# In-degrees counted by one-hot products ahead of the node stage, rows of 512 floats scattered, node stage reordered

**Profiler page.** How to read it: one execution, slowest core, us unless ns; L and a number is a source line. 1 busy time by engine, 2 the same in 40 slices (tenths; PEclk the granted TensorE clock), 3 DMA queues, 4 the chain that set the end, 5 groups by cost and what they waited for, 6 DMA issues and landing times.

```text
span 3535.8 us, 36714 instructions
## 1 busy us (share of the span) xinstructions
PE 2858.3 (81%) x11661; PEld 2003.1 (57%) x11661; DVE 1880.7 (53%) x3646; ACT 1071.5 (30%) x1703; POOL 1233.3 (35%) x945
## 2 busy tenths in 40 slices
PE   4666665666662899949999999999999999999998
PEld 2445444454441566626666666666666666666666
DVE  2664444554631667765555555555555555555552
ACT  1343344443431222222222222222222222222222
POOL 0355655556651232261222222232222222222321
PEclk7888888887886999979999999999999999999999
DMA  9333333323323666620111101001111111010000
GB/s 375 95 59 67 68 67 67 58 57 67 68 47 63 162 175 176 180 73 12 36 35 36 35 24 35 24 23 35 35 35 35 35 35 31 28 35 21 26 24 24
DMA packets 155019, 227.90 MB, mean 64 GB/s; under 512 B 53582, under 2 KB 53710, under 8 KB 154800
## 3 DMA queue, kind: packets, MB, share of 16 engines
q1 hardware_dynamic: 103472, 185.22, 18.4%
q0 software_dynamic: 51456, 41.69, 6.5%
HBM read 143.55 MB, written 83.06 MB: 64 GB/s over the span
## 4 chain that ended last, share of the span: by engine, by line
PE 46%; DVE 7%; issue 2%; ACT 0%; DVEq 0%
PE bank L80 11%; PE bank L82 10%; PE bank L81 10%; PE bank L1506 8%; PE bank L1498 2%; PE bank L1490 1%; PE bank L1429 1%; DVE w_v L1753 1%; DVE gates L1713 1%; DVE z L1765 1%; PE bank L1480 0%; DVE rest L1718 0%; DVE zn_lo L1668 0%; DVE place L1709 0%; DVE parts L1717 0%
## 5 line engine op out<-in xcount | busy, mean ns | idle before, releaser
L1398 POOL TENSOR_TENSOR halves<-hid,halves 128x500 fp32r<-128x500 f32 x160 | 200.3, 1252 | 930.8 <-ACT halves L1616 930.8
L80 PE MATMUL bank<-xn_lo,ph_hi 125*128 125x512 f32 x320 | 147.6, 461 | 303.3 <-POOL ph_lo L545 303.3
L80 PE MATMUL bank<-w_lo,halves 128*125 128x512 f32 (+1 forms) x720 | 344.7, 479 | 0.0
L1760 DVE TENSOR_TENSOR hid<-hid,bank 128x500 f32<-128x500 f32 x160 | 107.9, 674 | 424.5 <-PE bank L1490 424.5
L1616 ACT ACTIVATE halves<-hid 128x500 fp32r<-128x500 f32 x160 | 99.3, 621 | 702.5 <-DVE hid L1760 702.5
L1506 PE MATMUL bank<-kvp,qz 128*125 128x512 f32 x640 | 298.4, 609 | 6.7 <-DVE qz L1730 4.4
L533 POOL DMA_INDIRECT agg<-sums,dst_now x80 | 160.8, 2010 | 384.8 <-DMA agg<-sums,dst_now 254.7
L80 PE MATMUL bank<-x_lo,w_hi 128*128 128x500 f32 (+1 forms) x720 | 293.2, 407 | 1.9 <-DVE x_lo L1675 1.9
L81 PE MATMUL bank<-x_hi,w_lo 128*128 128x500 f32 (+1 forms) x720 | 289.5, 402 | 0.0
L82 PE MATMUL bank<-x_hi,w_hi 128*128 128x500 f32 (+1 forms) x720 | 288.7, 401 | 0.0
L82 PE MATMUL bank<-w_hi,halves 128*125 128x512 f32 (+1 forms) x720 | 283.5, 394 | 0.0
(11 more groups left out here) (327 smaller groups left out, 6758.9 us busy)
## 6 DMA issues: line engine op xcount, KB each, us to landing
agg<-zeros SPq DMA_DIRECT2D x16, 1300.0 KB, 16.4
mean<-agg SPq DMA_DIRECT2D x20, 910.0 KB
xn<-in_x SPq DMA_DIRECT2D x20, 896.0 KB
u<-in_x SPq DMA_DIRECT2D x20, 896.0 KB
u_dram<-u SPq DMA_DIRECT2D x20, 896.0 KB
w_proj<-in_x SPq DMA_DIRECT2D x20, 896.0 KB
z<-u_dram SPq DMA_DIRECT2D x20, 896.0 KB
out<-z SPq DMA_DIRECT2D x20, 896.0 KB
```

What stands on the lines that cost most here:

```text
L80: pe.matmul(out, weights[0], moving[1], start=first, stop=False)
L1398: pool.tensor_tensor(gated_lo[0:rows, n % 2, :], whole, gated_hi[0:rows, n % 2, :].bitcast(F32), ALU.subtract).then_inc(s_gl, 1)
L1760: dve.tensor_tensor(hid[:, n % 2, :], hid[:, n % 2, :], bank[6][:, 0:G], ALU.mult).then_inc(s_hm, 1)
```

**Old kernel.**

| what | value |
|---|---|
| median of three runs (lowest to highest) | 3540.66 us (3538.65 to 3542.51) |
| span of the profiled execution | 3535.8 us |
| PE, DVE, POOL, ACT busy over the span | 81%, 53%, 35%, 30% |
| node stage: first gather, last scatter issued | 114.51 us, 1119.41 us |
| PE busy between 260 and 620 us (node stage) | 222.09 of 360 us, clock 0.81 |
| PE busy between 1300 and 1500 us (convolution stage) | 194.99 of 200 us, clock 1.00 |

**Reference program.**

```python
msg = xn[edge_index[0]]                                            # gather: one row per edge
agg = jax.ops.segment_sum(msg, edge_index[1], num_segments=N)      # scatter-add by destination
deg = jax.ops.segment_sum(jnp.ones((E,), x.dtype), edge_index[1], num_segments=N)
agg = agg / jnp.maximum(deg, 1.0)[:, None]
conv_out = jax.nn.relu(agg @ W_conv + b_conv)
```

**Modification.** In the first stage VectorE writes, for each edge, a one-hot row of its destination's tile and one of its row within the tile, in bfloat16, and 80 accumulating products on TensorE make of them the table of all in-degrees; its reciprocal and its minimum with one are kept in SBUF for the convolution stage. The scatter moves 512 floats per row, with no count, and `agg` has 512 columns instead of 520. The first stage no longer waits for the zeros and the weights to land; their first users do. In the node stage GpSimd's list has one scatter and one gather in each quarter, where it had four gathers at the start of a group and scatters in the third and fourth quarter and two at the end; the edge products and the copies of sums are moved one quarter earlier to match.

```diff
 AGG_ROWS = 10240
+ZERO_DMAS = AGG_ROWS // (P * 5)
...
-    agg = nc.dram_tensor("agg", [AGG_ROWS, AGG_W], F32, kind="Internal").ap()
+    agg = nc.dram_tensor("agg", [AGG_ROWS, D], F32, kind="Internal").ap()
...
+
+                    pe.wait_ge(s_hot, 1)
+                    for n in range(NT):
+                        m = pe.matmul(bank[0][0:NT, 0:R], in_tile[0:R, n, :], in_row[0:R, n, :],
+                                      start=(n == 0), stop=(n == NT - 1))
+                    m.then_inc(s_deg, 1)
+                    pe.wait_ge(s_deg_in, 1)
+                    pe.transpose(bank[1][0:R, 0:NT], deg_in[:, :], ident[0:NT, 0:NT]).then_inc(s_deg_t, 1)
...
+                    ch.link(dve.tensor_scalar(dst_tile[0:R, :], dst_f[0:R, :], 1.0 / R, -0.496, ALU.mult, ALU.add))
+                    ch.link(dve.tensor_scalar(dst_tile[0:R, :], dst_tile[0:R, :], ROUND, None, ALU.add))
+                    ch.link(dve.tensor_scalar(dst_tile[0:R, :], dst_tile[0:R, :], -ROUND, None, ALU.add))
+                    ch.link(dve.scalar_tensor_tensor(dst_row[0:R, :], dst_tile[0:R, :], -float(R), dst_f[0:R, :], ALU.mult, ALU.add))
+                    dve.tensor_tensor(in_tile[0:R, :, :], tile_no[0:R, None, :].broadcast_to([R, NT, NT]),
+                                      dst_tile[0:R, :, None].broadcast_to([R, NT, NT]), ALU.is_equal)
+                    dve.tensor_tensor(in_row[0:R, :, :], row_no[0:R, None, :].broadcast_to([R, NT, R]),
+                                      dst_row[0:R, :, None].broadcast_to([R, NT, R]), ALU.is_equal).then_inc(s_hot, 1)
+                    dve.wait_ge(s_deg, 1)
+                    dve.tensor_copy(deg_in[:, :], bank[0][0:NT, 0:R]).then_inc(s_deg_in, 1)
+                    dve.wait_ge(s_deg_t, 1)
+                    dve.tensor_scalar(deg_has[0:R, :], bank[1][0:R, 0:NT], 1.0, None, ALU.min)
+                    ch.link(dve.tensor_scalar(deg_rec[0:R, :], bank[1][0:R, 0:NT], 1.0, None, ALU.max))
+                    ch.link(dve.reciprocal(deg_rec[0:R, :], deg_rec[0:R, :]))
...
-                    pool.memset(sums[:, :, D + 1:AGG_W], 0.0).then_inc(s_ch, 1)
-
-                    def gather(s, par):
-                        pool.wait_ge(s_src, s + 1)
-                        wait(pool, s_e, (s - 1) * C if not isinstance(s, int) or s >= 2 else 0)
+                    def gather(s, par, c):
+                        if c == 0:
+                            pool.wait_ge(s_src, s + 1)
+                        wait(pool, s_e, (s - 2) * C + c + 1 if not isinstance(s, int) or s >= 2 else 0)
                         settle(pool, s_past_pool)
-                        for c in range(C):
-                            pool.indirect_dma_start(
-                                out=gat[par][0:R, c, :], out_offset=None, in_=a["x"],
-                                in_offset=bass.IndirectOffsetOnAxis(ap=src_now[par][0:R, c:c + 1], axis=0),
-                            ).then_inc(s_gat[par], 16)
+                        pool.indirect_dma_start(
+                            out=gat[par][0:R, c, :], out_offset=None, in_=a["x"],
+                            in_offset=bass.IndirectOffsetOnAxis(ap=src_now[par][0:R, c:c + 1], axis=0),
+                        ).then_inc(s_gat[par], 16)
...
                     def step(s, par, half):
-                        gather(s, par)
+                        more = not isinstance(s, int) or s < NG - 1
                         later = not isinstance(s, int) or s >= 1
                         for j in range(C):
+                            x_low(s, par, j)
+                            if j == 0 and (not isinstance(s, int) or s >= 2):
+                                scatter(s - 2, par, C - 1)
+                            if j >= 1 and later:
+                                if isinstance(s, int) and s == 1 and j == 1:
+                                    pool.wait_ge(s_zeroed, 16 * ZERO_DMAS)
+                                scatter(s - 1, 1 - par, j - 1)
                             if j < 2:
-                                x_low(s, par, 2 * j)
-                                x_low(s, par, 2 * j + 1)
-                            if later and j >= 2:
-                                scatter(s - 1, 1 - par, j - 2)
+                                gather(s, par, j + 2)
+                            elif more:
+                                gather(s + 1, 1 - par, j - 2)
                             phi_low(s, j)
-                        if later:
-                            scatter(s - 1, 1 - par, 2)
-                            scatter(s - 1, 1 - par, 3)
+                    gather(0, 0, 0)
+                    gather(0, 0, 1)
                     groups(pool, step)
+                    scatter(NG - 2, (NG - 2) % 2, C - 1)
                     for c in range(C):
                         scatter(NG - 1, (NG - 1) % 2, c)
...
                                 products(s, j - 2)
-                            if later and j >= 2:
-                                edges(s - 1, 1 - par, j - 2)
+                            if later and j >= 1:
+                                edges(s - 1, 1 - par, j - 1)
                         if more:
                             turn(s + 1, 1 - par, 0)
-                        if later:
-                            edges(s - 1, 1 - par, 2)
-                        if more:
                             turn(s + 1, 1 - par, 1)
                         products(s, 2)
...
                     def copy_sums(s, par, j):
                         act.wait_ge(s_e, s * C + j + 1)
                         wait(act, s_scat, 16 * (s * C + j - C + 1))
-                        act.activation(sums[0:R, j, D:D + 1], count[par][0:R, j:j + 1], ACT.Copy)
-                        act.activation(sums[0:R, j, 0:D], bank[5][0:R, :], ACT.Copy).then_inc(s_ec, 1)
+                        act.activation(sums[0:R, j, :], bank[5][0:R, :], ACT.Copy).then_inc(s_ec, 1)
...
                                 x_high(s, par, 2 * j + 1)
-                            if later and j >= 2:
-                                copy_sums(s - 1, 1 - par, j - 2)
                             if j == 1 and (not isinstance(s, int) or s < NG - 1):
                                 root_x(s)
                             exp(s, j)
                             phi_high(s, j)
                             if j == 0 and later:
                                 normalise_gathered(s - 1, 1 - par)
+                            if later and j >= 1:
+                                copy_sums(s - 1, 1 - par, j - 1)
...
                     def prepare_mean(ch, s, par, half):
                         dve.wait_ge(s_agg[par], 32 * (half + 1))
-                        ch.link(dve.tensor_scalar(deg[0:R, 0, :], mean[par][0:R, :, D], 1.0, None, ALU.max))
-                        ch.link(dve.reciprocal(deg[0:R, 1, :], deg[0:R, 0, :]))
+                        wait(dve, s_mt, (s - 1) * (KC + 1) if not isinstance(s, int) or s >= 2 else 0)
                         dve.memset(mean[par][0:R, :, D + 1:D + 2], 1.0)
-                        dve.tensor_scalar(mean[par][0:R, :, D:D + 1], mean[par][0:R, :, D:D + 1], 1.0, None, ALU.min)
+                        dve.tensor_copy(mean[par][0:R, :, D], deg_has[0:R, bass.ds(s * C, C)])
                         for c in range(C):
-                            i = dve.tensor_scalar(mean[par][0:R, c, 0:D], mean[par][0:R, c, 0:D], deg[0:R, 1, c:c + 1], None, ALU.mult)
+                            i = dve.tensor_scalar(mean[par][0:R, c, 0:D], mean[par][0:R, c, 0:D],
+                                                  deg_rec[0:R, bass.ds(s * C + c, 1)], None, ALU.mult)
                         i.then_inc(s_mean, 1)
...
-                    sp.wait_ge(s_zeroed, 16 * (AGG_ROWS // (P * 5)))
-                    sp.wait_ge(s_dst, 16)
-                    sp.wait_ge(s_wv, 48)
```

More of the change, by code:

```diff
@@ L24 @@
 AGG_ROWS = 10240
+ZERO_DMAS = AGG_ROWS // (P * 5)
+ROUND = 12582912.0
 LN_EPS = 1e-5
@@ L138, in gps_layer_kernel @@
         block_mask = sb(mid, "block_mask", [P, P])
+        deg_rec = sb(mid, "deg_rec", [P, NT])
+        deg_has = sb(mid, "deg_has", [P, NT])
         first = ExitStack()
@@ L147, in gps_layer_kernel @@
         before = sb(first, "before", [P, R])
+        zeros = sb(first, "zeros", [P, 1, D])
         s_dst = sem("s_dst")
@@ L156, in gps_layer_kernel @@
             idx_f = sb(st, "idx_f", [NT, 2, R])
-            zeros = sb(st, "zeros", [P, 1, AGG_W])
+            tile_no = sb(st, "tile_no", [P, NT])
+            row_no = sb(st, "row_no", [P, R])
+            dst_tile = sb(st, "dst_tile", [P, NT])
+            dst_row = sb(st, "dst_row", [P, NT])
+            deg_in = idx_f[:, 0, :]
             node_no = sb(st, "node_no", [P, 1])
-            g_w = [sb(st, f"g_w{n}", [P, KC, D]) for n in "qkvo"]
+            g_all4 = sb(st, "g_w", [P, 4, KC, D])
+            g_w = [g_all4[:, k, :, :] for k in range(4)]
             proj2 = sb(st, "proj2", [P, 2, P])
@@ L179, in gps_layer_kernel @@
```

(45 more changed lines are left out.)

**Predicted.** The prediction took GpSimd's list with its serial scatters, not an engine, to bound the node stage. Its sum was 3540.7 - 100 (shorter groups) - 15 (shorter rows) + 33 (counting) = 3459 us, range 3400 to 3515.

**Effect.** New time over old: 1.0077, so slower.

The changed kernel takes 3566.64 us (median of four, 3563.64 to 3570.36) against 3540.52 us: a ratio of 1.0077, 95% interval 1.0063 to 1.0092, so it is slower by 26 us. The execution that was profiled took 3570.36 us, with a span of 3568.6 us against 3535.8 us.

The account below looks back on a forecast made before the run.

Parts of the forecast that it names:

- 100 us from a shorter group of the node stage: Node stage: groups fall from about 48 to 42 to 43 us, over about 18 groups 100 us off.
- What bounds the stage: Node stage: no engine binds, TensorE is busy 222 of 360 us; GpSimd's serial scatters set about 48 us a group.
- some 14 us: Node stage: expected distance from a group's fourth scatter to the next group's first, with 14.8 us of ScalarE work considered.
- 9.4 for the next two: Node stage: expected 9.4 us for each of the two distances from a group's first scatter to its third.
- about 10: Node stage: expected us from third to fourth scatter, through ph_lo, the last products, xn_hi and xn_lo.
- 42 to 43 us a group: Node stage: expected length of a group in the new order, nearly 6 us less than about 48.
- The strongest way to the other side: Node stage: queued gathers lengthen each landing by 3 us, group stays 48 us, total 3574 us; chance of slower 0.09.
- Rows of 2,048 bytes may land sooner: Node stage scatters: shorter rows may land sooner than those of 2,080 bytes; 15 us allowed as gain.
- About 33 us are added: Ahead of the node stage: counting adds 22 us at most of comparing, some 8 of products, 3 of small steps.
- The convolution stage gains nothing.: Convolution stage: full with TensorE work, so shorter VectorE steps gain nothing there.

**Why the prediction was wrong.**

The prediction was 3459 us, faster; measured were 3566.6 us, slower by 26. Its direction failed because one term of the sum, 100 us from a shorter group of the node stage, hardly came: the new order alone, without the counting, gained 16 us (3524.6 against 3540.5). The counting costs 39 us by itself: with counts ahead of the stage, the old order and rows as long as before, the kernel took 3579.6 us (the moved waits of the first stage are in it). This is the main cause of the measured outcome: a cost of 28 us that stands whole on the path ahead of the node stage, and some 10 more in the last stage, against a gain of 16. The shorter rows add some 3 us in the new order, an estimate from a group of 47.4 us with them and the counting against 47.2 without both.

**What bounds the stage: no engine, but GpSimd's list with its serial scatters.** Right for the kernel before: each of the three inner distances between scatters was 9.5 us, the fourth 19.3. In the new order the chain through VectorE and ScalarE sets the fourth, as the next part shows.

**The step that failed: "some 14 us" from a group's fourth scatter to the next group's first, "9.4 for the next two, and about 10" for the last, 42 to 43 us a group.** Measured were 15.8, 10.4, 9.8 and 11.4 us, 47.4 in all, against 47.8 before. Excesses of 1.8, 1.0, 0.4 and 1.4 us are 4.6 us a group and 83 us in 18 groups. (The four terms make 42.8 us; against 47.8 that is 90 us in 18 groups, not the 100 of the sum.) The estimate of 14 us took durations of VectorE's and ScalarE's steps from the kernel before and put them into an order in which something else runs beside them.

In the old order the six small steps that make the factors of the gathered rows fell into the time in which GpSimd waited for a landing, and its last took 0.16 us. In the new order a subtraction and an addition of GpSimd (ph_lo, the low half of the keys, and ks_acc, their running sum) run at that time, and two of VectorE's steps ended only when these did, after 1.31 and 1.19 us; the last of the six, st_shift, took 1.18 us in the median of the 20 groups. So ScalarE began to normalise the gathered rows 3.3 us after it began its last step before that (ph_hi) in the group looked at, where it was 1.0 us in the kernel before: 2.3 us late, and with it the chain to the next scatter.

Computing these factors a few microseconds earlier, while VectorE was idle, and nothing else, took st_shift to 0.16 us in every group, the distance to 13.3 us, the group to 43.9 and the kernel from 3566.6 to 3500.4 us. So most of the rhythm that was predicted was there to be had: of the 4.6 us that a group was too long, this call's place cost 3.5, of which 2.5 lay in this distance and 0.9 in the one from third to fourth scatter.

The Trainium skill has the rule ("SBUF — State Buffer", section "Who interferes with whom"): a VectorE instruction with two inputs in SBUF contends with a GpSimd instruction that reads SBUF, over ports that only one of the two holds at a time. The trace agrees: of the six steps the two long ones read two tensors from SBUF, and they end within 0.03 us of GpSimd's.

**The products of the last quarter.** "About 10" for the step from third to fourth scatter held 12 products of 2.9 us. In the new order TensorE idles before them, and in 11 of 15 groups the stretch that holds them was about 1.5 us longer, with the granted clock at 0.50 of full speed, its lower level of 1.2 GHz, through all of the products in one group, where they took 5.3 us after 1.6 us of idle time and another 5.4 a little earlier, and through part of them in the other ten, with a mean clock of 0.64 to 0.66. In the four others it was 1.00. Where the stretch was not longer the step took 10.3 us, else 11.5 us and more. That is about 1.1 us of the step's excess of 1.4, some 20 us in 18 groups, an estimate. Products that nobody reads, put into that idle time, left 7 of 15 groups long and the time at 3566.7 us, so what a full clock alone gives back is not shown. With VectorE's factors computed earlier 2 of 15 were long, and the step took 10.4 us.

**The strongest way to the other side** was that gathers between the scatters would lengthen each landing by 3 us. Scatters that waited for a landing came 0.3 to 0.9 us later (0.2 to 0.7 with the rows of before), not 3: the outcome named there, 3574 us, is near the measured one, but not by that way.

**"Rows of 2,048 bytes may land sooner"; 15 us were allowed.** They did not. In the old order, with the counting ahead, the kernel with rows of 2,048 bytes took 3592.8 us and with rows of 2,080 bytes 3579.6, with 9.7 us between scatters instead of 9.5 to 9.6. The 13 us are not sure, since one of four runs with the shorter rows took 3579.6 us too; that nothing was gained is.

**"About 33 us are added" for the counting.** Right: 17.4 us of comparing, 7.4 us of waiting for the 80 products and small steps make 28 us from the old end of VectorE's index work to the start of the node stage, and the first gather came 30.9 us later. The rest lies ahead of the counting and differs between executions: kernels with this same first stage had their first gather at 140.5 to 145.4 us.

**"The convolution stage gains nothing."** Right: 1.7 us. That the last stage would take 10 us longer was in no part of the sum. It did so in all five kernels with the counting (1987 to 1992 us) and in none of the three without (1977 to 1978). Two constants that the change lays into other memory are not the reason: that alone left the time at 3541.1 us. The trace points to small VectorE steps beside GpSimd's there too, 8.7 us longer in all, but no experiment shows it and the cause stays open.

**The sum after the fact:** 3459 us, 83 for the rhythm, 15 for the allowance that did not come and 10 for the last stage make 3567. That this meets the measured time to the microsecond is luck: it leaves the node stage 17 us shorter than before, where the profiles show 6.7, and it counts 33 us for a first gather that came 30.9 later; and the profiled execution of the changed kernel was 4 us above the median.

**What to carry to other kernels.**

A step's duration belongs to its neighbours as much as to itself: before a list is reordered, ask what each short step on the new chain will run beside, above all VectorE's small steps beside GpSimd's arithmetic. If the factors for a later step can be made in idle time, make them there; here that one moved call was worth 66 us, more than the whole reordering. And work that is lifted out of a loop onto the path ahead of it must be weighed against the loop's bound: with the count taken out and the rows as long as before the node stage took 1005.9 us, against 1004.9 with it, so the count had cost next to nothing there, and ahead of the stage it cost 28 us.

**What was not expected of the hardware.**

- A VectorE comparison that also wrote its sum took 0.331 to 0.345 us in all 80 places, in the new order too; without the sum it took 0.28 us at the median and 4.23 us at most; one of 3.38 us, begun at 600.53 us, ended 0.1 us after the third of three GpSimd instructions in a row (600.02 to 603.82 us). Least, median and most time in ns, with the sum and in the new order alone:

```profile
L779 DVE TENSOR_SCALAR_CACHE_REDUCE same<-dst_rows,dst_f x80: 331/333/345, 138.3 to 1053.0; 125x125 f32 x64, 125x125 f32<-125x125 int32 x16
```

and without it in the changed kernel:

```profile
L818 DVE TENSOR_SCALAR same<-dst_rows,dst_f x80: 274/279/4227, 168.1 to 1085.5; 125x125 f32 x64, 125x125 f32<-125x125 int32 x16
```

  The same section of the Trainium skill, "SBUF — State Buffer", "Who interferes with whom", sets the form that writes its accumulator apart from the other tensor_scalar, which can take the ports shared with GpSimd; these two rows agree. Writing the sum does not keep the hold away from the place: the next step, which reads two tensors from SBUF, took up to 3.85 us there, and up to 1.26 us in the changed kernel. The group is 47.2 us with the sum and 47.4 without, and the rows differ as well, so a price is not shown.
- Scattered rows with addition landed a little later at a length of 2,048 bytes than at 2,080: 9.68 to 9.73 us against 9.47 to 9.61 between scatters in the same order, and 8.7 against 8.5 to 8.6 us in the median from issue to landing. Why is not known; length and distance of the rows were changed together.
